# The closing barrier of a one-core program, with and without the queue drain of Pool

**Trace summary.** How to read it: one execution, slowest core, us unless ns; L and a number is a source line. 1 busy time by engine, 2 the same in 40 slices (tenths; PEclk the granted TensorE clock), 3 DMA queues, 4 the chain that set the end, 5 groups by cost and what they waited for, 6 DMA issues and landing times. The chain is left out here.

```text
span 1496.0 us, 38366 instructions
## 1 busy us (share of the span) xinstructions
PE 1433.1 (96%) x13021; PEld 1047.0 (70%) x13021; DVE 1214.9 (81%) x3509; ACT 874.9 (58%) x1907; POOL 722.8 (48%) x1133
## 2 busy tenths in 40 slices
PE   7889999999999999999999999999999888999995
PEld 4566777777777777777777777777777555777773
DVE  6677888888888888888888888888888773888886
ACT  3356776776767776677777766777776632222220
POOL 4113444544454445444555445555554331566665
PEclk9999999999999999999999999999999999999998
DMA  7998666666766666666666666667777313454641
GB/s 144 172 232 196 116 114 109 112 115 113 115 113 112 116 118 113 115 115 117 113 111 115 114 113 112 114 114 117 113 109 108 105 31 125 152 162 161 194 126 38
DMA packets 253411, 183.32 MB, mean 123 GB/s; under 512 B 29446, under 2 KB 251849, under 8 KB 253216
## 3 DMA queue, kind: packets, MB, share of 16 engines
q1 hardware_dynamic: 232976, 165.14, 57.7%
q10 hardware_dynamic: 13328, 12.00, 2.9%
q0 software_dynamic: 6912, 3.73, 1.3%
HBM read 55.78 MB, written 38.04 MB: 63 GB/s over the span
## 5 line engine op out<-in xcount | busy, mean ns | idle before, releaser
L1026 DVE TENSOR_REDUCE mx<-bank 128x2 f32<-128x512 f32 (+1 forms) x768 | 509.4, 671 | 125.2 <-PE bank L1508 102.6
L764 ACT ACTIVATE pt<-bank 128x512 f32<-128x512 f32 x768 | 436.4, 596 | 147.5 <-PE bank L1435 130.7
L1471 PE MATMUL bank<-xnT,weff 128*128 128x256 f32 x1024 | 247.6, 385 | 1.3 <-ACT xnT L856 0.8
L551 POOL TENSOR_TENSOR parts<-rest,parts 128x512 bf16<-128x512 f32 x128 | 149.4, 1167 | 194.5 <-ACT parts L781 194.5
L1471 PEld LDWEIGHTS bank<-xnT,weff 128*128 128x128 f32 x1024 | 187.5, 191 | 26.2 <-ACT xnT L856 1.0
L1511 PE MATMUL bank<-stack 96*128 96x256 bf16 x1024 | 197.2, 274 | 7.2 <-DVE mx L1026 7.0
L1433 PE MATMUL bank<-stack 128*128 128x256 bf16 x1024 | 196.1, 272 | 1.8 <-ACT pt L764 1.8
L1511 PEld LDWEIGHTS bank<-stack 96*128 96x128 bf16 x1024 | 85.3, 97 | 94.2 <-issue 47.8
L775 ACT ACTIVATE parts<-bank,bqk 128x256 bf16<-128x256 f32 x256 | 106.4, 467 | 67.0 <-PE bank L1471 64.8
L1662 PE MATMUL bank<-eT,ew 128*128 128x320 f32 x512 | 143.3, 433 | 0.8 <-ACT eT L898 0.8
L1435 PE MATMUL bank<-tri,identb 128*128 128x226 bf16 x512 | 133.5, 261 | 0.0
(11 more groups left out here) (169 smaller groups left out, 2692.9 us busy)
## 6 DMA issues: line engine op xcount, KB each, us to landing
stack<-parts SPq DMA_DIRECT2D x384, 128.0 KB, 4.6
stack<-parts SPq DMA_DIRECT2D x768, 64.0 KB, 2.6
slots_scratch<-zeros ACTq DMA_DIRECT2D x16, 650.0 KB, 5.6
xr<-x SPq DMA_DIRECT2D x32, 256.0 KB
out<-obuf SPq DMA_DIRECT2D x32, 256.0 KB, 3.2
ew<-w_gate SPq DMA_DIRECT2D x32, 256.0 KB, 3.9
ew<-w_up SPq DMA_DIRECT2D x32, 256.0 KB, 4.8
ew<-w_down SPq DMA_DIRECT2D x32, 256.0 KB, 4.2
```

Source lines behind the costliest of these rows:

```text
L551: pool.tensor_tensor(parts[:, j, 2, :], rest[:, j % 2, :], parts[:, j, 1, :], ALU.subtract).then_inc(lo_ready, 1)
L764: act.activation(pt[:, u % PTR, :], S2[u % 2][:, :], ACT.Exp).then_inc(p_ready, 1)
L1026: dve.reduce_max(dst, src, AX.X).then_inc(s1_read, 1)
L1471: last = pe.matmul(bank[:, t * WIN:(t + 1) * WIN], weff[:, b, c, qk * D + t * P:qk * D + (t + 1) * P], xnT[:, par, c, :], start=(c == 0), ...
```

**Old kernel.**

- time, median of 3 runs: 1499.58 us (1499.39 to 1502.19)
- the profiled execution's span, first to last instruction: 1496.0 us
- PE busy: 1433.1 us (96%)
- DVE busy: 1214.9 us (81%)
- ACT busy: 874.9 us (58%)
- POOL busy: 722.8 us (48%)
- mean granted TensorE clock: 0.992 of full speed

**Task.**

```python
def reference(x, ...):
    x = x + _layernorm(_L0_attn_ref(_layernorm(x), proj_local, proj_global, Wl_in, ...))
    x = x + _layernorm(_L0_ffn_ref(_layernorm(x), w_router, w_gate, w_up, w_down))
    return x

def _L0_ffn_ref(x, w_router, w_gate, w_up, w_down):
    ...
    slot = jnp.where(accepted, top1 * C + pos, E * C)
    buf = jnp.zeros((E * C + 1, H), dtype=x.dtype).at[slot].set(xt)
    buf = buf[:E * C].reshape(E, C, H)
    g = jnp.einsum('ech,ehf->ecf', buf, w_gate)
    u = jnp.einsum('ech,ehf->ecf', buf, w_up)
    y = jnp.einsum('ecf,efh->ech', jax.nn.silu(g) * u, w_down)
    out_tok = y.reshape(E * C, H)[jnp.clip(slot, 0, E * C - 1)]
    out_tok = jnp.where(accepted[:, None], out_tok * gate[:, None], 0.0)
    return (xt + out_tok).reshape(B, S, H)
```

**Modification.** The block that holds the five streams is opened with a flag. With the flag off, the end of the block has a drain of Pool's queue ahead of the closing barrier; with the flag on, that drain is not there. The streams themselves, with SyncE's waits on `o_out` and `oe_out`, are the same.

```diff
-        block = ctx.enter_context(nc.Block())
+        block = ctx.enter_context(nc.Block(no_gpsimd_drain=True))
```

**Forecast.** The prediction took the tail after Pool's last store issue as the place that matters: removing the drain's exposed 2.4 us from 1499.58 us gives 1497.2 us, a gain of 0.16%, expected between 1495.0 and 1499.8 us.

**After the run.** About level: a run takes 0.35% less time than it did.

| | before | with the flag |
|---|---|---|
| time, median of 11 runs each | 1499.07 us (1494.55 to 1503.07) | 1493.16 us (1489.71 to 1496.57) |
| span of the profiled execution | 1496.0 us | 1487.8 us |
| that execution's own time | not listed | 1489.71 us |

The ratio is 0.9965, 95% interval 0.9952 to 0.9977: the changed kernel is faster by 0.35%, or 5.2 us of 1499.07 us (3.4 to 7.2 us by the interval). The two medians lie 5.91 us apart, inside this interval.

The account below looks back on a forecast made before the run.

Parts of the forecast that it names:

- only the tail matters: After the arithmetic: 6.82 us from Pool's last store issue (1489.18 us) to the span's end (1496.0 us), with no engine computing.
- SyncE's wait for the landing of the stores stays: End of program: output stores take 2.1 us in the median from issue to landing; SyncE's waits for them are untouched.
- the drain begins beside that landing and only its rest counts: Pool's closing drain begins at about 1489.2 us; its first 2.1 us are hidden by SyncE's wait, the rest is exposed.
- no other work moves: Whole kernel: removing the drain adds nothing and moves no other engine's work.
- the mis-sized term: Pool's closing drain past the last store's landing: 1493.7 - 1491.3 = 2.4 us given back by its removal.
- its upper bound: The most the removal could give back: the whole 4.7 us left for Pool's drain, the barrier and the closing code.
- The landing: The last store was taken to land at about 1491.3 us, 2.1 us counted from the end of its issue.
- The drain's end: Pool's closing drain was supposed to end near 1493.7 us, just ahead of the instruction load.
- the one late instruction load: A 0.01 MB load in the tail, read at about 1494 us, suggesting some closing code is loaded late.
- The other side: Drain only a flush, over during landing; closing code's load starts a microsecond later: 1500.6 us, no chance of its own given.

**Why the prediction was right in its place and wrong in its size.**

**The main cause.** The 5.2 us of gain are the drain of Pool's queue that closes the block. In the kernel before, this drain ends at 1495.8 us, while SyncE, the last other engine, stands in the closing barrier from 1490.5 us on; with the flag SyncE waits there 0.2 us instead of 5.5 us. With one drain written by hand at the end of Pool's stream, and the flag still on, the time went back to 1498.64 us, 1.0001 of the kernel before.

**Right:** that only the tail matters, the stretch from the end of the last store's issue to the end of the span, that SyncE's wait for the landing of the stores stays, that the drain begins beside that landing and only its rest counts, and that no other work moves. The tail went from 6.82 to 1.59 us.

**Wrong, the mis-sized term:** the rest of the drain behind the landing of the last store was put at 1493.7 - 1491.3 = 2.4 us, and its upper bound at 4.7 us. It measured 5.3 us, from SyncE's entry into the barrier at 1490.5 us to the drain's end at 1495.8 us. Both ends of the subtraction were off, the landing by 1.0 us and the drain's end by 2.1 us.

- *The landing.* The 2.1 us from the issue of a store to its landing were counted from the end of the last issue's row, to 1491.3 us. They run from its start: 1488.20 + 2.1 = 1490.3 us, which is where SyncE leaves its wait. This hid 1.0 us of the drain, and it is why even the upper bound was under the gain. The Trainium skill, "Perfetto Trace Analysis", section "DMA Instruction — SWDGE (GPSIMD)", says that the end of such a row is the end of descriptor generation and not of the data's movement; the trace agrees, with a row of 0.98 us inside a landing of 2.1 us. The Trainium skill, "DMA: Bandwidth & Descriptors", section "Anatomy of one DMA — SWDGE (gpsimd) path", puts the fixed part of one such transfer at about 2.0 us; the 2.1 us here agree.
- *The drain's end.* It was put just ahead of the one late instruction load, at 1493.7 us, because that load was read at about 1494 us. It lies at 1497.40 to 1498.05 us: the 40 slices in which it was seen cover 1474 to 1500 us, and not 1474 us to the end of the span at 1496.0 us. With the flag on it lies at 1489.65 to 1490.10 us, with the span's end at 1487.8 us. So in both kernels the load comes behind the last instruction; it marks nothing in the tail, and time that was kept free for it and for the barrier belonged to the drain. The barrier itself is 0.2 us in both kernels.

**The other side** was that the drain is a mere flush, over while the store lands, and that the instruction load moves later. The load is behind the end in both kernels. A mere flush is what a drain of Pool with no indirect transfer ahead of it does. The timeline and the drain's line of the kernel before, at its start:

```profile
1.88 0.15 POOL L513 IOTA iota_e<- 128x32 f32 x1
```

```profile
L514 POOLq DRAIN  x1: 927/927/927, 1.2 to 1.2; - x1
```

This drain ends at 2.1 us, 0.1 us after the work ahead of it. After indirect transfers it is another thing: written behind a wait for all landings it took 6.6 us; put after 11 us of other work of Pool it still ended 6.7 us after the last of it; after the 64 indirect transfers of the program's first part, all landed, it took 5.3 us in the middle of the program; and a second drain right behind the first took 41 ns. So it is not a wait for data and not something that was already running beside Pool, but time that begins with the drain. That the indirect transfers since the last drain bring it about fits all of these runs, but in none does a drain follow a long stretch of arithmetic alone. What happens in this time no trace here shows.

**What would have found the size:** the page has no row for the closing barrier, but the trace has: the instructions of the line that closes the block show the drain with its duration. The timeline lists only computing instructions and the issues of Pool's transfers, and the prediction read the 6.8 us without rows as something to be divided by guess.

**What to carry to other kernels.**

Where a program's tail has time without rows, look up the instructions of the line that closes the block, and compare the end of each engine's drain with the end of the last wait for data; the later one sets the end. The drain of Pool after 144 indirect transfers took 6.6 us here beyond the last issue, of which 5.3 us were exposed, and it could be left out because SyncE already waits for the landing of all stores. Count a landing from the start of the issue, and check it against the waiting engine's own rows. Where slices are turned into times, divide the window that they cover, which can run past the end of the span.

**What the runs showed that was not expected.**

- A drain of Pool ends 0.1 us after the work ahead of it when that work is only arithmetic (the first 13 us of the program). It takes 5.3 us after 64 landed indirect transfers, and ends 6.5 us after the last issue with 79 of them since the drain before it and 6.6 us with 144. With one store it ended 1.2 us after the issue, together with the landing.
- Neither the landing of the transfers nor 11 us of other work shortens it, and a drain right behind another takes 41 ns.
- The row of Pool's closing drain starts before Pool is done with the work ahead of it, at 1486.5 us with two stores still to issue: it is 9.3 us long, of which 6.6 us lie behind the last issue.
- The one late instruction load lies behind the span's end in both kernels, by 1.4 us or more before and by 1.8 us or more with the flag.
